# Order of the prologue of a two-layer graph attention kernel: TensorE spreads a_heads first, GpSimd splits wo after wa

**Trace summary.** How to read it: one execution, slowest core, us unless ns; L and a number is a source line. 1 busy time by engine, 2 the same in 40 slices (tenths; PEclk the granted TensorE clock), 3 DMA queues, 4 the chain that set the end, 5 groups by cost and what they waited for, 6 DMA issues and landing times.

```text
span 765.9 us, 16834 instructions
## 1 busy us (share of the span) xinstructions
PE 721.7 (94%) x5480; PEld 703.0 (92%) x5480; DVE 617.9 (81%) x1931; ACT 562.0 (73%) x1510; POOL 456.8 (60%) x593
## 2 busy tenths in 40 slices
PE   6599999999999999999999999999999999999753
PEld 3489999999999999999999999999999999999742
DVE  7657888888888888888888888898888888988741
ACT  4257777877787778777877778778877788787622
POOL 7132566565766676566666765666657656665535
PEclk9899999999999999999999999999999999999975
DMA  6000011111101111111001111110011111100100
GB/s 216 28 28 3 1 43 42 43 43 42 42 11 34 42 42 42 43 42 43 16 28 42 43 42 43 43 43 26 17 43 42 43 42 43 43 29 1 29 28 28
DMA packets 29834, 29.61 MB, mean 39 GB/s; under 512 B 1970, under 2 KB 29618, under 8 KB 29746
## 3 DMA queue, kind: packets, MB, share of 16 engines
q1 hardware_dynamic: 29746, 28.52, 12.1%
HBM read 20.13 MB, written 8.39 MB: 37 GB/s over the span
## 4 chain that ended last, share of the span: by engine, by line
PE 91%; DVE 4%; issue 2%; ACT 2%; POOL 1%; DMA 0%; POOLq 0%; DVEq 0%; ACTq 0%
PE at_ps L446 15%; PE wh_ps L364 8%; PE mix_ps L369 8%; PE mix_ps L364 8%; PE wh_ps L365 8%; PE wh_ps L369 8%; PE mix_ps L365 8%; PE ffn_ps L364 4%; PE ffn_ps L365 4%; PE ffn_ps L369 4%; PE ffn_ps L497 4%; PE sc_ps L435 4%; PE sc_ps L424 2%; PE wh_ps L379 2%; PE ffn_ps L506 2%
## 5 line engine op out<-in xcount | busy, mean ns | idle before, releaser
L364 PE MATMUL wh_ps<-wh_hi,hT_hi 128*128 128x344 f32 x384 | 137.4, 360 | 10.3 <-issue 6.0
L364 PE MATMUL mix_ps<-wo_hi,hc_hi 128*128 128x258 f32 x512 | 130.3, 291 | 0.8 <-ACT wh L704 0.8
L1103 POOL TENSOR_TENSOR prob<-prob,pinv 128x512 f32<-128x512 f32 x64 | 66.6, 1040 | 105.3 <-DVE pinv L853 105.3
L446 PE MATMUL at_ps<-probT,wh 128*128 128x128 f32 x1024 | 125.6, 276 | 2.2 <-DVE y L863 1.6
L365 PE MATMUL mix_ps<-wo_lo,hc_hi 128*128 128x258 f32 x512 | 126.0, 283 | 0.0
L365 PE MATMUL wh_ps<-wh_lo,hT_hi 128*128 128x344 f32 x384 | 124.5, 327 | 0.0
L446 PEld LDWEIGHTS at_ps<-probT,wh 128*128 128x128 f32 x1024 | 119.3, 192 | 4.8 <-issue 2.2
L649 ACT ACTIVATE prob<-masked,nshift 128x128 f32<-128x128 f32 x256 | 99.8, 392 | 22.3 <-DVE masked L848 22.2
L1136 POOL TENSOR_TENSOR yg<-yn,gamma_b 128x512 f32<-128x512 f32 x32 | 41.6, 1299 | 120.0 <-ACT yn L620 120.0
L364 PEld LDWEIGHTS mix_ps<-wo_hi,hc_hi 128*128 128x128 f32 x512 | 97.1, 190 | 1.2 <-ACT hc_hi L685 1.2
L365 PEld LDWEIGHTS mix_ps<-wo_lo,hc_hi 128*128 128x128 f32 x512 | 96.7, 189 | 0.0
(11 more groups left out here) (121 smaller groups left out, 1920.9 us busy)
## 6 DMA issues: line engine op xcount, KB each, us to landing
x_sb<-in_x SPq DMA_DIRECT2D x32, 256.0 KB, 3.0
xr<-in_x SPq DMA_DIRECT2D x32, 256.0 KB, 3.2
out<-out_sb SPq DMA_DIRECT2D x32, 256.0 KB, 2.2
wh_raw<-in_L_gnn_W_heads SPq DMA_DIRECT2D x2, 512.0 KB, 4.6
wo_raw<-in_L_gnn_W_out SPq DMA_DIRECT2D x1, 1024.0 KB, 7.2
w_raw<-in_L_gnn_w SPq DMA_DIRECT2D x2, 256.0 KB, 7.0
a_out_b<-in_L_gnn_a_out SPq DMA_DIRECT2D x1, 256.0 KB, 8.0
b_b<-in_L_gnn_b SPq DMA_DIRECT2D x1, 128.0 KB, 6.2
```

The lines of the kernel that those rows point to most:

```text
L364: pe.matmul(dst, w_hi[c], m_hi[c], start=(c == 0), stop=False)
L446: last = pe.matmul(at_v[:, c * N:(c + 1) * N], wh[:, par, b, c * P:(c + 1) * P], probT[:, b, c // 2, :], start=True, stop=True)
L1103: pool.tensor_tensor(prob[:, b, :, :], prob[:, b, :, :], pinv[:, b, :].rearrange("p (h m) -> p h m", m=1).to_broadcast([P, H, N]), ALU.mul ...
```

**Old kernel.**

- median time: 767.88 us
- the profiled execution, its time: 767.67 us
- its span: 765.9 us
- TensorE, products busy: 721.7 us (94%)
- VectorE busy: 617.9 us (81%)
- ScalarE busy: 562.0 us (73%)
- GpSimd busy: 456.8 us (60%)
- TensorE in the chain that ended last: 91%

**Task.**

```python
Wh = jnp.einsum('bnf,hfo->bhno', x, W)
f1 = jnp.einsum('bhno,ho->bhn', Wh, a[:, :O])
f2 = jnp.einsum('bhno,ho->bhn', Wh, a[:, O:])
e = f1[:, :, :, None] + f2[:, :, None, :]
e = jnp.where(e > 0, e, LEAKY_ALPHA * e)
e = jnp.where(adj[None, None] > 0, e, NEG_INF)
attn = jax.nn.softmax(e, axis=-1)
return jnp.einsum('bhnm,bhmo->bhno', attn, Wh)
...
h = jax.nn.elu(_gat_heads(enc_inputs, adj, W_heads, a_heads))
h = jnp.transpose(h, (0, 2, 1, 3)).reshape(B, N, -1)
out = _gat_heads(h, adj, W_out[None], a_out[None])[:, 0]
out = jax.nn.elu(out)
ffn = jnp.maximum(out @ w1 + b1, 0.0) @ w2 + b2
```

**Patch.** TensorE spreads all four heads' rows of a_heads before it transposes the first pair; before, it spread two, transposed, and spread the other two. GpSimd waits for `wa_lo` before it subtracts for `wo_lo`. Nothing behind the prologue is changed.

```diff
@@ -541,10 +541,9 @@
             pe.wait_ge(ones_set, 1)
             pe.wait_ge(a_in, 16)
-            spread_a(range(0, 2))
+            spread_a(range(0, H))
             pe.wait_ge(ident_set, 1)
             transpose_h(0)
-            spread_a(range(2, H))
             pe.wait_ge(ident_r_set, 1)
@@ -1162,6 +1161,7 @@
                 pool.wait_ge(wh_hi_set, g + 1)
                 pool.tensor_tensor(wh_lo[:, :, c], wh_raw[:, :, c], wh_hi[:, :, c].bitcast(F32),
                                    ALU.subtract).then_inc(wh_lo_set, 1)
+            pool.wait_ge(wa_lo_set, 1)
             pool.wait_ge(wo_hi_set, 1)
             pool.tensor_tensor(wo_lo[:, :, 0:O], wo_raw[:, :, :], wo_hi[:, :, 0:O].bitcast(F32),
                                ALU.subtract).then_inc(wo_lo_set, 1)
```

**Outcome.** Run time went down by 0.54%.

With the change the kernel takes 763.48 us (median of six runs, 763.03 to 764.88) against 767.86 us (767.56 to 768.41). The ratio is 0.9946, with a 95% interval of 0.9934 to 0.9959, so it is faster by 0.54%, about 4.2 to 4.4 us. The profiled execution is the slowest of the six: 764.88 us, with a span of 763.0 us.

What follows compares the result with a forecast made beforehand. TensorE was taken as the busy engine after 20.5 us, its start held by VectorE. wa near 16.3 us plus 1.3 us gave a restart at 17.6 us, a gain of 2.9 us: 765.0 us, range 763.7 to 767.0.

Steps and rivals of the forecast that it cites:

- GpSimd's subtractions lock VectorE's two small instructions out: Prologue, split of wa: 3.38 and 2.26 us fall to about 0.18 each; last product to TensorE's start 6.55 to 1.3 us.
- the spreads in front delay the transposes by 3.3 us and wa by 2.3 us: Prologue, new spread order: transposes start near 11.0 us, hT_lo 2.7 us later, wa comes near 16.3 us.
- TensorE resumes near 17.6 us: Projection's restart after two blocks: 16.3 + 1.3 = 17.6 us instead of 20.5, a gain of 2.9 us.
- the mask gets in ahead of GpSimd: Prologue, behind the split of wa: VectorE makes the mask before GpSimd's 4.19 us hold, its next instruction being already queued.
- the strongest way to a slower kernel: Prologue: GpSimd first, mask and block copy wait 4.19 us, TensorE resumes near 21.8 us, 769.1 us; chance of slower 0.07.
- the sum ended at TensorE's restart: Prologue: the terms were added up to TensorE's restart near 17.6 us, a gain of 2.9 us.
- could add up to about 0.7 us: After TensorE's restart: an earlier rise of its clock could add a gain of up to about 0.7 us.
- The reason given for a limit: After the restart: GpSimd's two splits run to about 23.3 us, and VectorE's next small casts may wait for them.
- a shift of the start reaches the end whole: From 20.5 us to the end of 765.9 us: TensorE is busy, batch pairs follow on, the whole shift should arrive.

**Why the prediction was right, and where it was too small.**

The change makes the kernel faster by 0.54% (763.48 us against 767.86). The main cause is that GpSimd's subtraction for wo no longer holds VectorE. Before, VectorE's cast and subtraction of 16 elements a row for wa took 3.38 and 2.26 us and ended with GpSimd's instructions; with the change they take 0.17 and 0.18 us. With GpSimd's wait alone the kernel took 762.10 us against 767.41 us. With the new order of the spreads alone it took 769.97 us, and the cast again 3.24 us.

- Said: GpSimd's subtractions lock VectorE's two small instructions out for as long as one of them runs. Right. With the subtraction for wo cut into four, no wait moved, the cast took 0.51 us and ended at the end of the first part, and the kernel took 763.41 us. The Trainium skill has such a lock in "SBUF — State Buffer", section "Who interferes with whom": VectorE and GpSimd share a pair of ports, taken for a whole instruction, and VectorE needs it in its two-port modes (which casts and tensor_scalar can enter) or, against a GpSimd instruction that reads SBUF, with two inputs in SBUF. (SBUF is the memory in which the operands lie, PSUM the one to which TensorE writes.) This case's traces agree: the cast, the subtraction of two inputs in SBUF and, in the run with four parts, the mask (1.27 us instead of 0.22) were held; the copy of the first block out of PSUM (0.52 us) and the next pair's statistics (0.74 us for two) ran beside GpSimd unslowed.
- Said: the spreads in front delay the transposes by 3.3 us and wa by 2.3 us. Right: the transposes started 3.2 us later, and the cast of wa, which follows the sums, started at 16.15 us instead of 13.98 us, 2.2 us later. So this half of the change is a cost that the other half pays for. Without it the third block of the projection started at 15.80 us instead of 17.37 us, and with both parts the time on the same chip was 762.84 us, 0.7 us above the wait alone. The two intervals overlap (0.9915 to 0.9948 and 0.9922 to 0.9955). In the timelines the cost is 1.9 us at the first product of `project_out` and 1.8 us at the last one; beyond that the profile of the wait alone took 35.2 us and that of both parts 34.0 us, which leaves 0.6 us of it. So the cost is shown by the timelines and only suggested by the times.
- Said: TensorE resumes near 17.6 us. It was 17.37 us, a gain of 3.1 us where 2.9 was forecast.
- Said: the mask gets in ahead of GpSimd, so the strongest way to a slower kernel doesn't come about. Right, by 0.16 us (16.45 and 16.61 us). (That way was priced at 769.1 us; a restart at 21.8 us instead of 20.5 gives 769.2 us.)
- Too small: the sum ended at TensorE's restart, and TensorE's clock was only something that "could add up to about 0.7 us". It belonged in the likeliest case. The products show the clock's rise to 2.4 GHz at 19.2 us instead of 24.65 us, and in a second profile of the changed kernel at once with the restart. TensorE now idles for less than 0.1 us before it restarts, where it had idled 4.3 us. The other runs go the same way: behind an idle time of 5.1 us (new order of the spreads alone) the clock rose 5.9 us after the restart, behind 4.3 us (kernel before) 4.2 us after it, behind 1.3 us (four parts) 3.6 us after it, and behind next to none 1.8 us after it and at once. That the shorter idle time brings the earlier rise rests on this comparison; no run changed the idle time alone. The earlier rise made 3.1 us into 4.25 us at the last copy of the projection. The reason given for a limit was right: GpSimd's next instruction (w_lo, the subtraction for the feed-forward's weights, to 23.15 us) holds VectorE's neg_f, the first small instruction behind the projection, until 23.18 us, in both profiles, so that VectorE's next instruction starts 3.97 us sooner than before the change. So the term was 0.84 us, not "up to about 0.7", and should have been added: 2.9 and 0.84 us off 767.88 give 764.1 us, not 765.0. The measured median of 763.48 us lies 0.2 us under the range's low end of 763.7; the ratio of 0.9946 applied to 767.88 us gives just 763.7.
- Said: a shift of the start reaches the end whole, since TensorE is busy and each pair follows from the one before. Right in the second profile up to the last product of `project_out`, where 3.9 of 4.1 us were kept. In the first profile 1.0 us more was lost on the way, in an execution whose clock was granted at 0.79 from 706 to 714 us.
- The remaining 0.2 to 0.4 us up to the 4.2 to 4.4 us of the result (4.6 us on the chip of the experiments) isn't explained step by step. From the last product of `project_out` with hi parts to the end it took 35.2 us in four of six profiles and 34.0 us in two; the kernel with both parts shows each once, with a clock of 0.50 and 0.62 from 746 to 760 us. That scatter is larger than the remainder.

**What to carry to other kernels.**

When a tiny VectorE instruction takes microseconds, compare it with its like elsewhere and look which GpSimd instruction ends at the same moment; busy time hides such a stall. Then let GpSimd begin a long, non-urgent instruction behind the VectorE instructions that TensorE waits for, or cut it into parts: in this kernel the first was worth 5.3 us of 767 and the second 4.0 us. Test the halves of a change apart, since one may pay for the other, and follow a shift past the first restart, through the clock and the next hold.

**What the runs showed of the hardware that was not expected.**

- The hold goes both ways. While VectorE runs products of two SBUF tensors, 0.41 us each, back to back, GpSimd's nbias of two elements takes 0.46 us; before the change, with VectorE idle, it took 0.19 us. The second profile of the changed kernel and that with the wait alone show 0.46 us again. Kernel after, timeline:

```profile
24.43 0.41 DVE L975 CUSTOM_DVE_ANT_0 e<-wo_raw,a_out_b 128x256 f32<-128x256 f32 x1
24.44 0.46 POOL L1091 TENSOR_TENSOR nbias<-nmean,rstd 128x2 f32<-128x2 f32 x1
```

- GpSimd instructions that follow each other without a gap still let VectorE in between, one instruction behind each part, and four parts cost GpSimd only 0.4 us (4.61 us against 4.19).
- The granted clock can fall for a few us in one execution (0.79 between 706 and 714 us, where TensorE was busy for 5.3 of 8 us) and not in another of the same kernel, and about 1 us of 763 was lost there. Two profiles of the changed kernel differ by 2.2 us in their span, half of what the change is worth.
- The profile's granted clock can stand at 1.00 while the products run at the lower pace. From 17.4 to 18.7 us of the kernel after it says 1.00, and products of 344 columns begin 0.29 us apart, as slowly per column as at 0.50 from 710 to 712 us (256 columns in 0.21 us). In such a stretch the distance of the products tells the clock, and not the granted clock.
